# Whole-chunk joins, leaders in preparation, and the last layer's target side moved, in a four-layer graph network

## The diff under test

The join of equal keys covers the whole chunk in sage1, sage2 and mean: two more blocks of the match matrix, two more matmuls, one add of four rows instead of two adds of two. Leaders on the target keys are computed in setup for all chunks, no longer in sage1. The key rows of mean are made by transposes instead of a load. The last layer's target side moves from mean to final, and final no longer finds duplicates between the halves. One dense part moves from sage2 to sage1; step lengths, hand-off times and TIMES are new.

```diff
+FAR = 2.0 ** 25
-DENSE = {"gcn": (11,) * 6, "sage1": (10,) * 3, "sage2": (10,) * 5, "mlp": (10,) * 2, "mean": (10,) * 3}
+DENSE = {"gcn": (11,) * 6, "sage1": (10,) * 4, "sage2": (10,) * 4, "mlp": (10,) * 2, "mean": (10,) * 3}
 TIMES = {
...
-HANDOFF = {VECTOR: 120, SCALAR: 130, TENSOR: 200, GPSIMD: 2300, SYNC: 2300}
+HANDOFF = {VECTOR: 170, SCALAR: 190, TENSOR: 200, GPSIMD: 2300, SYNC: 2300}
...
+def combine_columns(nc, ps, same, msg, whole=False):
+    for h in range(U):
+        terms = [(b, b) for b in range(h * U, (h + 1) * U)]
+        if whole and h == 0:
+            terms += [(U + u, T + u) for u in range(U)]
+        for n, (b, block) in enumerate(terms):
+            last = nc.tensor.matmul(ps[:, h * HALF:(h + 1) * HALF], msg[:, b, :], same[:, block, :],
+                                    start=(n == 0), stop=(n == len(terms) - 1))
...
# setup, VectorE, behind the histogram and the weights
+            for i in range(NCH):
+                row = row_banks[i % 2]
+                junk = junks[i % 2]
+                dve.wait_ge(spread, i + 1)
+                if i >= 2:
+                    dve.wait_ge(matched, i - 1)
+                for t in range(T):
+                    h = t // U
+                    nc.vector.scalar_tensor_tensor(
+                        out=junk[:, t, :], in0=row[:, h * HALF:(h + 1) * HALF], scalar=keyF[:, 1, i * T + t:i * T + t + 1],
+                        in1=k.mask[:, t % U, :], op0=ALU.is_equal, op1=ALU.mult, accum_out=countd[:, i, t:t + 1])
+                for u in range(U):
+                    last = nc.vector.scalar_tensor_tensor(
+                        out=junk[:, T + u, :], in0=row[:, 0:HALF], scalar=keyF[:, 1, i * T + U + u:i * T + U + u + 1],
+                        in1=k.one[:, :], op0=ALU.is_equal, op1=ALU.mult, accum_out=seend[:, i, u:u + 1])
+                last.then_inc(matched, 1)
+            dve.wait_ge(matched, NCH)
+            link(nc.vector.scalar_tensor_tensor(out=dupd[:, :, :], in0=countd[:, :, :], scalar=EARLIER,
+                                                in1=rec[:, :, SKD:SKD + T], op0=ALU.is_ge, op1=ALU.mult))
+            link(nc.vector.tensor_tensor(k.leadh[:, :, :], dupd[:, :, :], keys[1], ALU.add))
+            link(nc.vector.scalar_tensor_tensor(out=fard[:, :, :], in0=seend[:, :, :], scalar=FAR, in1=k.leadh[:, :, U:T],
+                                                op0=ALU.mult, op1=ALU.add))
+            nc.vector.tensor_copy(k.leadd[:, :, 0:U], k.leadh[:, :, 0:U])
+            nc.vector.tensor_tensor(k.leadd[:, :, U:T], fard[:, :, :], spare[:, :, U:T], ALU.min)
# setup, TensorE, behind the histogram
+            pe.wait_ge(rows_set, 1)
+            for i in range(NCH):
+                if i >= 2:
+                    pe.wait_ge(matched, i - 1)
+                row = row_banks[i % 2]
+                tiles(lambda t: nc.tensor.transpose(row[:, t * P:(t + 1) * P],
+                                                    keyF[:, 1, i * T + t:i * T + t + 1].to_broadcast([P, P]),
+                                                    k.ident[:, :])).then_inc(spread, 1)
...
# match of a whole chunk
+    if e.whole:
+        for u in range(U):
+            last = nc.vector.tensor_scalar(e.same[c][:, T + u, :], key_half(e, c, 0), field(k, i, c, key)[:, U + u:U + u + 1],
+                                           weight[:, U + u:U + u + 1], ALU.is_equal, ALU.mult)
...
# adds, GpSimd
-    h = 0 if name == "add0" else 1
+    parts = {"add0": range(U), "add1": range(U, T), "add": range(T)}[name]
...
-    for t in range(h * U, (h + 1) * U):
+    for t in parts:
...
# sage1
-                    Node("spread", TENSOR, 480), Node("krow", SCALAR, 500), Node("lead", VECTOR, 1630, after=(("add1", 1, 0),)), Node("dup", VECTOR, 80), Node("leader", VECTOR, 80)]
-                 + edge_tail(True, SCALAR) + fill_nodes(FILL))
+                    Node("spread", TENSOR, 560), Node("krow", SCALAR, 500)]
+                 + edge_tail(True, SCALAR, whole=True) + fill_nodes(FILL))
...
# mean
-        nodes = (update[:3] + fetch_nodes(2, "mix_u") + update[3:]
-                 + [Node("mix3", TENSOR, 1390), Node("out", VECTOR, 610),
-                    Node("put_out", SYNC, 450, after=(("out", 0, 0),), main=False),
-                    Node("get_side", SYNC, 900, after=(("out", 0, 0),), main=False)]
-                 + edge_tail(True, SCALAR, match_after=(("get_keys", 1, 0),))
-                 + [Node("get_keys", SYNC, 450, after=(("match", 0, 0),), main=False)])
+        nodes = (update[:3] + fetch_nodes(2, "mix_u") + update[3:-2]
+                 + [Node("put_y", SYNC, 450, after=(("addx", 0, 0),), main=False),
+                    Node("get_side", SYNC, 900, after=(("addx", 0, 0),), main=False)]
+                 + [Node("spread", TENSOR, 560), Node("krow", SCALAR, 500), Node("first", VECTOR, 880), Node("far", VECTOR, 120), Node("near", VECTOR, 120)]
+                 + edge_tail(True, SCALAR, whole=True))
...
# final
-        nodes = ([Node("uniq", VECTOR, 1720, after=(("get_keys", 1, 0),)), Node("drop", VECTOR, 80),
-                  Node("rows", VECTOR, 250, after=(("write_d", 1, 0), ("write_s", 1, 0))),
-                  Node("get_keys", SYNC, 450, after=(("uniq", 0, 0),), main=False),
-                  Node("get_out", SYNC, 450, after=(("write_d", 1, 0),), main=False),
-                  Node("write_d", GPSIMD, 5100, after=(("get_out", 0, 0), ("rows", 0, 0)), main=False, adds="dst")]
+        nodes = ([Node("rows", VECTOR, 120, after=(("write_d", 1, 0),)),
+                  Node("get_out", SYNC, 450, after=(("write_d", 1, 0),), main=False)]
+                 + ln("d_", after=(("get_out", 0, 0),))
+                 + [Node("turn_d", TENSOR, 700), Node("dT", SCALAR, 500), Node("mix_d", TENSOR, 1600), Node("out_d", VECTOR, 610),
+                    Node("write_d", GPSIMD, 5100, after=(("out_d", 0, 0),), main=False, adds="dst")]
                  + ln("s_", after=(("get_side", 1, 0),))
                  + update_nodes("write_s")
```

More of the change, by code:

```diff
@@ L50 @@
 TIMES = {
-    "gcn": (218240, (
[39 rows of a table removed]
-    )),
[28 rows of a table removed]
-    )),
[31 rows of a table removed]
-    )),
-    "mlp": (876578, (
[38 rows of a table removed]
-    )),
-    "mean": (55027, (
[27 rows of a table removed]
-    )),
-    "final": (21689567, (
[21 rows of a table removed]
+    "gcn": (232002, (
[39 rows of a table added]
+    )),
[32 rows of a table added]
+    )),
[27 rows of a table added]
+    )),
+    "mlp": (175097, (
[33 rows of a table added]
+    )),
+    "mean": (51809, (
[26 rows of a table added]
+    )),
+    "final": (1175445, (
[22 rows of a table added]
     )),
@@ L473, in combine_rows @@
     return last
-def combine_columns(nc, ps, same, msg):
-    for b in range(T):
-        h = b // U
-        last = nc.tensor.matmul(ps[:, h * HALF:(h + 1) * HALF], msg[:, b, :], same[:, b, :],
-                                start=(b % U == 0), stop=(b % U == U - 1))
+def combine_columns(nc, ps, same, msg, whole=False):
[6 more added lines that the diff above has]
+                                    start=(n == 0), stop=(n == len(terms) - 1))
     return last
@@ L529, in __init__ @@
         self.h2d = edge_rows("h2_dst")
-        self.outd = edge_rows("out_dst")
+        self.y2d = edge_rows("y2_dst")
         self.split = dram("bias_split", (5, 3, D), BF16)
@@ L554, in __init__ @@
         self.leadd = sb("leadd", [P, NCH, T], I32)
+        self.leadh = sb("leadh", [P, NCH, T], I32)
+        self.spare = sb("spare", [P, T], F32)
+        self.one = sb("one", [P, HALF], BF16)
 def fill_rows(eng, table, a, b, row, filled, c, z=0, rows=ZR):
@@ L610, in setup_phase @@
         krows = sb("krows", [P, 4, P], F32)
+        lps = ctx.enter_context(nc.psum_tensor("lps", [P, CH], F32))
+        row_banks = (kps.rearrange("p n q -> p (n q)"), lps)
+        junks = [sb(f"junk{b}", [P, T + U, HALF], BF16) for b in range(2)]
+        countd = sb("countd", [P, NCH, T], F32)
+        seend = sb("seend", [P, NCH, U], F32)
+        dupd = sb("dupd", [P, NCH, T], F32)
+        fard = sb("fard", [P, NCH, U], F32)
         zero_set, const_set, memzero = sem("zero_set"), sem("const_set"), sem("memzero")
@@ L638, in _ @@
             nc.gpsimd.memset(k.ones[:, :], 1.0)
+            nc.gpsimd.memset(k.one[:, :], 1.0)
+            nc.gpsimd.iota(k.spare[:, :], pattern=[[1, T]], base=DUMP, channel_multiplier=T,
+                           allow_small_or_imprecise_dtypes=True)
             nc.gpsimd.memset(k.eps[:, :], EPS)
@@ L1039, in __init__ @@
         self.spread = "spread" in main_steps(nodes[0])
+        self.whole = "add" in [n.name for n in nodes[0]]
         self.nodes = nodes
@@ L1043, in __init__ @@
         self.krow = [sb(f"krow{c}", [P, CH], F32) for c in L]
-        self.same = [sb(f"same{c}", [P, T, HALF], F32) for c in L]
+        self.same = [sb(f"same{c}", [P, T + U if self.whole else T, HALF], F32) for c in L]
         if width is None:
@@ L1092, in match_keys @@
```

(112 more changed lines are left out.)

98 lines of the change are left out of this document (48 added, 50 removed), and 363 rows, old and new, of the table TIMES.

## The computation

```
h = relu(layernorm(x)); x = x + gcn(h)
    # deg = count(src); w = deg^-1/2[src] * edge_weight * deg^-1/2[dst], 0 where src == dst
    # segment_sum(w * h[dst], src) + h / deg
h = relu(layernorm(x)); x = x + sage(h)
    # twice: relu(mean over dst of h[src] @ W_l.T + b + h @ W_r.T)
h = relu(layernorm(x)); x = x + mlp(h, edge_attr)
    # msgs = relu([h[src], h[dst], edge_attr] @ mW1 + mb1) @ mW2 + mb2, mean over dst
    # upd = relu([h, agg] @ uW1 + ub1) @ uW2 + ub2 + h; layernorm(upd) * gamma + beta
h = relu(layernorm(x))
mean = segment_sum(h[dst], src) / max(count(src), 1)
x = x + relu(h @ W_self.T + b_self + where(count(src) > 0, mean @ W_neighbor.T + b_neighbor, 0))
```

## Baseline

| | before |
|---|---|
| time, median of 3 runs | 6251.42 us (6249.92 to 6262.98) |
| the profiled execution's own time, and its span | 6243.26 us, 6241.4 us |
| mean granted TensorE clock | 0.827 of full speed |
| busy share of the span: TensorE, VectorE, ScalarE, GpSimd | 67%, 65%, 57%, 62% |

### One profiled run, no edit

One profiled execution on the slowest core, in us unless ns is written; L12 is line 12 of the kernel. 1 busy time (PEld: TensorE's weight loads), 2 busy tenths in 40 slices (PEclk: granted clock), 3 DMA queues, 4 the chain that ended last, 5 costly groups with the idle time before them and its releaser, 6 DMA issues. The chain is left out here.

```text
span 6241.4 us, 87193 instructions
## 1 busy us (share of the span) xinstructions
PE 4174.1 (67%) x24724; PEld 3256.9 (52%) x24724; DVE 4046.7 (65%) x19803; ACT 3582.5 (57%) x8902; POOL 3845.5 (62%) x3227
## 2 busy tenths in 40 slices
PE   1184777777566776888847888886888873443434
PEld 1053556666455555777635665664766652332323
DVE  1094777878689884677736666774888774453534
ACT  0003777777577774788746566664777772433333
POOL 6605667775477765676555677774666655555564
PEclk7596889889788887999978998997999985666666
DMA  9903666666466665665447787884555533222221
GB/s 251 312 2 113 184 173 173 177 176 155 114 151 154 156 131 131 139 145 134 101 118 207 208 227 206 222 214 115 128 127 117 121 72 107 75 89 80 87 80 43
DMA packets 905914, 891.86 MB, mean 143 GB/s; under 512 B 132706, under 2 KB 686060, under 8 KB 905362
## 3 DMA queue, kind: packets, MB, share of 16 engines
q1 hardware_dynamic: 560968, 588.59, 29.6%
q0 software_dynamic: 224000, 235.91, 22.5%
q10 hardware_dynamic: 120460, 61.78, 3.7%
HBM read 358.81 MB, written 533.16 MB: 143 GB/s over the span
## 5 line engine op out<-in xcount | busy, mean ns | idle before, releaser
L1129 POOL DMA_INDIRECT node<-sage_comb,leadd x400 | 648.6, 1621 | 306.2 <-DMA node<-sage_comb,leadd 160.6
L1129 POOL DMA_INDIRECT sums<-mean_comb,leads x200 | 323.8, 1619 | 182.1 <-DMA sums<-mean_comb,leads 84.5
L1129 POOL DMA_INDIRECT sums<-mlp_same,leadd x200 | 325.6, 1628 | 139.0 <-issue 54.9
L1129 POOL DMA_INDIRECT node<-gcn_comb,leads x200 | 326.0, 1630 | 129.7 <-issue 62.9
L2031 POOL DMA_INDIRECT out<-final_y,final_rows_s x200 | 199.8, 999 | 317.9 <-DVE final_y L2187 262.8
L444 PE MATMUL final_p<-ident,final_h 128*128 128x128 f32 x400 | 94.9, 381 | 383.9 <-ACT final_h L438 260.1
L814 PE MATMUL hist<-lo,hi 128*126 128x400 f16 x800 | 165.2, 366 | 258.5 <-issue 165.5
L570 POOL DMA_INDIRECT gcn_x<-in_x,gidx x200 | 200.9, 1004 | 182.5 <-DVE gcn_y L1259 126.9
L570 POOL DMA_INDIRECT mlp_a<-node,gidx x200 | 202.9, 1014 | 176.6 <-DVE mlp_v L1748 109.1
L570 POOL DMA_INDIRECT sage_a<-node,gidx x200 | 203.0, 1015 | 137.2 <-PE sage_p L453 65.2
L451 PE MATMUL sage_p<-wT,sage_dhT 128*128 128x128 f32 x1280 | 255.9, 326 | 40.1 <-ACT sage_dhT L997 16.6
(11 more groups left out here) (359 smaller groups left out, 16857.7 us busy)
## 6 DMA issues: line engine op xcount, KB each, us to landing
node<-b SPq DMA_DIRECT2D x400, 256.0 KB
sums<-zero_row SPq DMA_DIRECT2D x400, 256.0 KB
node<-zero_row ACTq DMA_DIRECT2D x50, 1152.0 KB
sage_dx<-in_x SPq DMA_DIRECT2D x80, 256.0 KB
out<-sage_dy SPq DMA_DIRECT2D x80, 256.0 KB
gcn_dx<-in_x SPq DMA_DIRECT2D x66, 256.0 KB
out<-gcn_dy SPq DMA_DIRECT2D x66, 256.0 KB
x_src<-xs SPq DMA_DIRECT2D x50, 256.0 KB
```

The lines of the kernel that those rows point to most:

```text
L1129: pool.indirect_dma_start(table, bass.IndirectOffsetOnAxis(ap=leads[:, i * G + c, t:t + 1], axis=0), e.comb[c][:, t, :], None, element_off ...
```

## Measured

Change in run time: +0.98%.

| | before | after |
|---|---|---|
| median, 10 runs each | 6250.67 us (6236.20 to 6270.25) | 6313.10 us (6293.31 to 6336.48) |
| ratio, with its 95% interval | | 1.0098 (1.0078 to 1.0117) |
| profiled execution: span, granted TensorE clock | 6241.4 us, 0.827 | 6299.8 us, 0.847 |

The kernel became about 1 per cent slower. The two traces can be laid side by side because a barrier stands between the stages. First the gathers of GpSimd by tile in the kernel before, then in the changed kernel; the pair of numbers behind the durations is the first and last start, and the first start marks where a stage begins.

What follows compares the result with a forecast made beforehand. No engine is full; each stage is bound by its fullest engine's work plus order and hand-off waits. 6251 + 168 (setup join) - 50 (sage) - 20 (final) - 20 (order lists) = 6329, about 6330 us, range 6170 to 6450.

Steps and rivals of the forecast that it cites:

- The setup join lies fully on the path, 168 us: Setup: target-key join behind the histogram, 50 chunks times six compares at 478 + 81 ns, adds 168 us on VectorE.
- The end of the histogram: Setup: last histogram matmul taken to run at 440 us, followed at once by the table and a barrier.
- The sage stages gain 50 us: Sage stages: joined adds drop one landing wait per chunk, counted as 50 us net.
- half of it was counted on: Sage adds: GpSimd waited 161 us for landings of its own adds; half of that can go.
- TensorE rose less than forecast: Both sage stages: TensorE rises from 1202 to about 1310 us of 1600, two 256-column matmuls per chunk adding about 55 us each.
- The mean stage gains nothing, the rest 20 us: Mean: added VectorE work equals lost add waits, 0; new order lists elsewhere give -20 us.
- The final stage gains 20 us, for it has slack, and its first step waits for less: Final: TensorE goes from 466 to some 660 us, but slack and no wait for source writes give -20 us.
- The way I named to a faster kernel: Looser first step cuts final from 1076 to 900 us, sage stages lose 80: about 6160 us; faster given 0.24.

## Afterwards

### Why the prediction was right, and where it was not

The forecast was 6330 us, slower; 6313.10 us were measured, slower. The direction was right, but the closeness of the total is luck: the setup, the sage stages and the mean stage came out 132 us below what they were put at, the final stage and the rest 113 us above it. One step failed in its direction and four were mis-sized.

- **The main cause of the slower kernel** is two losses against gains that don't cover them: the join of equal target keys in setup, put behind the histogram, makes that stage 117.9 us longer, and the final stage takes 78.8 us more; sage1, sage2, mlp and mean give back 158 us. The loss of the final stage comes from the order of its steps: with that order alone computed in another way, and the same work, the stage took 1054.8 us instead of 1148.6 on one chip, and the kernel 6122.91 us instead of 6215.62, which is 0.9909 of the kernel before.
- **The setup join lies fully on the path, 168 us.** Right in kind: it begins at 461.7 us, right behind the histogram, and setup became longer by almost all of it. The size was off: 121 us of compares and 117.9 us of stage. The step was adding listed durations, 478 and 81 ns, as if they followed each other; the compares start 0.404 us apart, since one's listed span reaches into the next. The kernel before had this in its trace: the same compares start 0.40 to 0.41 us apart there, and its rows list 84.8 and 16.2 us busy for 200 of them, which is 151 us for 300. The Trainium skill, "Perfetto Trace Analysis", section "Per-instruction lifecycle: what the profiler-reported window actually captures", says that for VectorE and ScalarE the reported span runs from execution to the acknowledgement of the write, and that the next one may begin to read before that. By that rule, listed spans of neighbours overlap; the trace agrees, with 0.47 us listed at 0.40 us of distance. The end of the histogram was also misread, at 440 us; its last matmuls start at 462.2 us. That did not enter the sum.
- **Whether the join could have been had for nothing in the quiet middle of setup** was not in the prediction. With the join moved ahead of the histogram setup took 595.0 us, 12 less: while the DMA engines are full, a compare starts every 2.80 us instead of every 0.40.
- **The sage stages gain 50 us**, from adds that no longer wait for the landing of an add before them. Right in direction, mis-sized: they gained 18.0 and 78.0 us, 96 together, and mostly elsewhere. GpSimd's wait for landings of its adds fell from 160.6 to 36.3 us, where half of it was counted on, but its wait there for ScalarE's sums rose from 29.4 to 134.3, so that before the adds it idles only 12 us less in all; before the gathers of sage2 it idles 52 us less. TensorE rose less than forecast, from 1202 to 1226 us and not to 1310; the matmuls with the matrix of equal keys took 291 us where they took 215, 76 us more and not some 110. How the 96 us divide between joined adds, leaders that left sage1 and the dense part that moved was not tested.
- **The mean stage gains nothing, the rest 20 us.** Mean gained 36.0 us, with 35 us more of VectorE in it. The term left out is the last layer's target side, which leaves this stage: with it put back into mean the stage took 844.2 us, 37 us more than on the same chip without it, and near the 837.7 of the kernel before on another. So the balance of VectorE's added work and saved add waits seems to have been about right, though the order of mean's steps differed between these kernels too. mlp gained 25.9 us, and gcn showed +19.6 us in this pair of traces alone.
- **The final stage gains 20 us, for it has slack, and its first step waits for less.** This is the step that failed: it lost 78.8 us. TensorE's work had been put at 660 us and was 560, so more work than expected is not the reason. That the stage has slack was true: with the moved layer's steps emptied it was only 25 to 43 us shorter (1129.6 us, against 1155.1 in the trace of the result and 1172.2 on the same chip). But slack of engines says nothing on where a queue that works in a fixed order will stand. The way I named to a faster kernel, that the looser first step unlocks the stage, was wrong in the same manner: loosening it alone in the kernel before changed nothing (ratio 0.9985, 0.9967 to 1.0002), and with the new steps the order computed from it costs 94 us. Nor were the 480 us in which GpSimd idles there all waiting: 172 us of them are the 0.30 us ahead of almost every transfer.
- **What stays open** is why this order is worse on the chip. The traces show where it waits, not which rule of the order brings that about. With the bad order GpSimd stands for 29 us or more in six of the stage's ten rounds, each time for the result of the source side, and in the good one never for more than 19.3. Long waits alone don't tell the orders apart, though: the kernel before has seven of 22.6 to 27.4 us in a stage of 1076, and the changed kernel with a plain order (lowest round first, then lowest stream) has eight of 19 to 25 in one of 1154.0. The order of the run with the layer moved back was bad as well (six waits of 40 to 42 us, 1188.4 us, with the least work of all), so orders of this kind are easily met.

### What to carry to other kernels

Where every engine works off a list fixed beforehand, a dependency that is dropped changes the list, and the list can cost more than the dependency: keep the order while the wait is loosened, and time the two apart. A stage like this last one, in which no engine was over 57 per cent busy in any of the orders timed, isn't priced by work; look at the longest waits of the queue that feeds it and how often they recur. Work that leaves a stage is a term of the sum, like work that comes. For the cost of repeated small operations take the distance of their starts, not the sum of their listed durations.

### What the runs showed of the hardware

With the join moved ahead of the histogram, VectorE ran its compares while all DMA engines were busy (share 1.11, 334 GB/s, 43 to 289 us of setup): it mostly began one every 2.80 us (the distances lie between 2.1 and 4.2), 1.40 us from a compare to its read of the sum and 1.40 to the next compare, and the profile puts the gaps down to issue. With the DMA engines quiet it began one every 0.40 us. The operands were in PSUM and SBUF all the time. GpSimd was issuing gathers in the same stretch, but they are not needed for it: from 290 to 310 us GpSimd was idle, the DMA share was still 1.06 and then 0.52, and the compares still came 2.1 to 4.2 us apart; from 310 to 316 us, with the share at 0.00, they came 1.4 to 2.1 us apart, and from 316 us on 0.41. So the slow pace goes with the DMA traffic and outlasts it by some 6 us. What the instruction waits for was not tested.

The Trainium skill, "SBUF — State Buffer", section "🔬 SBUF: two separate sides", says that the engines' ports and the DMA ports are disjoint, so that a compute operation and a DMA cannot slow one another, and that on the engines' side only the port pair that VectorE and GpSimd share causes contention. In these rows the time is lost ahead of the instruction and not in it (0.48 us listed where it waits, 0.47 where it doesn't), so they don't contradict the rule on ports, but here VectorE went at a seventh of its pace while the DMA engines were full.

Something alike is seen in the final stage of the kernel before, in windows over 56 us in which GpSimd issued 42 transfers (72 per cent busy), and over the 20 us behind it in which it issued none:

```profile
core 0: us, PE busy (x) PEld busy (x) DVE busy (x) ACT busy (x) POOL busy (x), PEclk, DMA share, GB/s
5604.00:5660.00 56.00, 15.26 (x58) 10.63 (x56) 13.27 (x86) 12.68 (x30) 40.51 (x42) 0.50 0.32 92
5663.00:5683.00 20.00, 15.06 (x88) 10.97 (x89) 15.48 (x63) 11.24 (x27) 0.00 (x0) 0.88 0.00 0
```

VectorE is busy 24 per cent of the first and 77 per cent of the second, TensorE 27 and 75. Seven of the ten rounds have such a gap of GpSimd, of 22.6 to 27.4 us. Whether the engines are slowed by the transfers or only have little to do until they are through is not settled.
